# Folding the running maximum one bank sooner and turning it after three weighting steps

## The edit

`fold_tops` folds the halves of `tops` after bank 4 instead of after bank 5. `last_tops` then folds bank 5 directly into `tops_q` as two blocks of 256 columns, and the piece of 65 keys as before. The negated maximum is taken on VectorE ahead of the second statistics of batch b-2. TensorE turns the maximum behind three instead of six weighting chunks and spreads it behind ten instead of thirteen. The counts of the semaphore `max_step` follow.

```diff
+    STEPS = PAIRS + 2
...
             def keep_tops(b):
                 wait(act, "scores_done", PARTS * b + 1)
-                wait(act, "max_step", PARTS * (b - 1) + PAIRS)
+                wait(act, "max_step", STEPS * (b - 1) + PAIRS - 1)
...
+            def fold_tops(b):
+                wait(dve, "max_step", STEPS * b + PAIRS - 2)
+                dve.tensor_tensor(tops_q[:, :], tops[:, 0:T * 128], tops[:, T * 128:], ALU.max).then_inc(S["max_step"], 1)
+
             def last_tops(b):
-                wait(dve, "max_step", PARTS * b + PAIRS - 1)
-                dve.tensor_tensor(tops_q[:, :], tops[:, 0:T * 128], tops[:, T * 128:], ALU.max).then_inc(S["max_step"], 1)
+                for c in range(2):
+                    block = ps_s[:, (PAIRS - 1) * BANK + c * T * 128:(PAIRS - 1) * BANK + (c + 1) * T * 128]
+                    if c == 0:
+                        wait(dve, "scores_done", PARTS * b + PAIRS)
+                    wait(dve, "max_step", STEPS * b + PAIRS - 1 + c)
+                    dve.tensor_tensor(tops_q[:, :], block, tops_q[:, :], ALU.max).then_inc(S["max_step"], 1)
                 wait(dve, "scores_done", PARTS * b + PARTS)
-                wait(dve, "max_step", PARTS * b + PAIRS)
+                wait(dve, "max_step", STEPS * b + PAIRS + 1)
                 dve.tensor_tensor(tops_q[0:KR, :], ps_last[0:KR, :], tops_q[0:KR, :], ALU.max).then_inc(S["max_step"], 1)
...
                     more_tops(b, 4)
-                    more_tops(b, 5)
+                    fold_tops(b)
                     last_tops(b)
+                    negated_max(b)
                 if has(-2):
                     statistics2(b - 2, par)
-                if has(0):
-                    negated_max(b)
...
                 if has(-1):
-                    weigh(b - 1, earlier, 1 - par, 0, range(0, 6))
+                    weigh(b - 1, earlier, 1 - par, 0, range(0, 3))
                 if has(0):
                     turn_max(b)
                 if starting(b):
                     idle(ps_o, 2 * FILL)
                 if has(-1):
-                    weigh(b - 1, earlier, 1 - par, 0, range(6, KC))
+                    weigh(b - 1, earlier, 1 - par, 0, range(3, 10))
                 if has(0):
                     spread(b)
                 if starting(b):
                     idle(ps_o, 3 * FILL)
                 if has(-1):
+                    weigh(b - 1, earlier, 1 - par, 0, range(10, KC))
                     weigh(b - 1, earlier, 1 - par, 1, range(KC))
```

More of the change, by code:

```diff
@@ L720, in more_tops @@
                 else:
-                    wait(dve, "max_step", PARTS * b + k - 1)
+                    wait(dve, "max_step", STEPS * b + k - 1)
                 dve.tensor_tensor(tops[:, :], ps_s[:, k * BANK:(k + 1) * BANK], tops[:, :], ALU.max).then_inc(S["max_step"], 1)
+            def fold_tops(b):
+                wait(dve, "max_step", STEPS * b + PAIRS - 2)
+                dve.tensor_tensor(tops_q[:, :], tops[:, 0:T * 128], tops[:, T * 128:], ALU.max).then_inc(S["max_step"], 1)
             def last_tops(b):
-                wait(dve, "max_step", PARTS * b + PAIRS - 1)
-                dve.tensor_tensor(tops_q[:, :], tops[:, 0:T * 128], tops[:, T * 128:], ALU.max).then_inc(S["max_step"], 1)
+                for c in range(2):
[4 more added lines that the diff above has]
+                    dve.tensor_tensor(tops_q[:, :], block, tops_q[:, :], ALU.max).then_inc(S["max_step"], 1)
                 wait(dve, "scores_done", PARTS * b + PARTS)
-                wait(dve, "max_step", PARTS * b + PAIRS)
+                wait(dve, "max_step", STEPS * b + PAIRS + 1)
                 dve.tensor_tensor(tops_q[0:KR, :], ps_last[0:KR, :], tops_q[0:KR, :], ALU.max).then_inc(S["max_step"], 1)
@@ L1085, in turn_max @@
             def turn_max(b):
-                wait(pe, "max_step", PARTS * b + PARTS)
+                wait(pe, "max_step", STEPS * b + STEPS)
                 for t in range(T):
```

## What the kernel has to compute

```python
q = _layernorm(x)
kp = jnp.einsum('bsd,ed->bse', ctx, Wk)
vp = jnp.einsum('bsd,ed->bse', ctx, Wv) + bv
qp = jnp.einsum('bsd,ed->bse', q, Wq) + bq
scores = jnp.einsum('bqd,bkd->bqk', qp, kp) * scale
probs = jax.nn.softmax(scores, axis=-1)          # the maximum of each row is needed here
o = jnp.einsum('bqk,bkd->bqd', probs, vp)
x = x + jnp.tanh(g_xattn[0]) * (jnp.einsum('bqd,ed->bqe', o, Wo) + bo)
x = x + jnp.tanh(g_ffn[0]) * moe(_layernorm(x))  # 8 experts, one for each row, and a shared one
```

## The kernel as it stood

| what | value |
| --- | --- |
| median of three runs | 373.43 us |
| profiled execution, its own time | 371.81 us |
| its span in the trace | 370.0 us |
| TensorE matmul (PE), busy | 342.3 us, 93% |
| VectorE (DVE), busy | 264.6 us, 72% |
| ScalarE (ACT), busy | 195.0 us, 53% |
| GpSimd (POOL), busy | 176.1 us, 48% |
| mean granted TensorE clock | 0.986 |

### Its profile

How to read it: one execution, slowest core, us unless ns; L and a number is a source line. 1 busy time by engine, 2 the same in 40 slices (tenths; PEclk the granted TensorE clock), 3 DMA queues, 4 the chain that set the end, 5 groups by cost and what they waited for, 6 DMA issues and landing times.

```text
span 370.0 us, 8754 instructions
## 1 busy us (share of the span) xinstructions
PE 342.3 (93%) x2304; PEld 301.3 (81%) x2305; DVE 264.6 (72%) x788; ACT 195.0 (53%) x514; POOL 176.1 (48%) x312
## 2 busy tenths in 40 slices
PE   6888999999999999999999999988896999999995
PEld 5778899889888888888888888967775888888784
DVE  2767777887888888888888887762575666666445
ACT  2364586584764846648567476365130554555420
POOL 7411233555655556564565632424470365656640
PEclk9999999999999999999999999999699899999999
DMA  6970541733606426155162350303112232332175
GB/s 213 312 233 3 179 138 41 236 89 134 205 24 213 127 93 213 39 188 157 63 219 66 128 181 18 101 0 96 48 58 58 57 91 84 86 85 80 50 267 189
DMA packets 45612, 44.98 MB, mean 122 GB/s; under 512 B 3088, under 2 KB 40096, under 8 KB 45584
## 3 DMA queue, kind: packets, MB, share of 16 engines
q1 hardware_dynamic: 43312, 39.97, 34.8%
q0 software_dynamic: 2272, 4.67, 3.8%
HBM read 36.87 MB, written 7.76 MB: 121 GB/s over the span
## 4 chain that ended last, share of the span: by engine, by line
PE 55%; DVE 18%; issue 11%; ACT 7%; POOL 4%; DMA 2%; SPq 1%; DVEq 1%; ACTq 1%; POOLq 0%
PE ps_o L1106 12%; PE ps_s L1070 12%; DVE tops L722 5%; PE ps_s L1348 5%; PE ps_s L1320 3%; DVE tops_q L726 3%; PE ps_s L1322 3%; PE ps_s L1321 3%; PE ps_s L1335 2%; PE ps_q L1149 2%; DVE probs_t_all L744 2%; ACT probs_t_all L552 2%; POOL rstd L424 1%; PE ps_s L1155 1%; PE ps_q L1088 1%
## 5 line engine op out<-in xcount | busy, mean ns | idle before, releaser
L1070 PE MATMUL ps_s<-q_t,ctx_raw 128*128 128x256 f32 x384 | 100.6, 383 | 1.4 <-ACT q_t L529 1.1
L1106 PE MATMUL ps_o<-ctx_rows_all,probs_t_all 128*128 128x129 f32 (+1 forms) x832 | 100.4, 274 | 0.0
L1106 PEld LDWEIGHTS ps_o<-ctx_rows_all,probs_t_all 128*128 128x128 f32 (+1 forms) x832 | 97.8, 191 | 1.8 <-issue 0.3
L1070 PEld LDWEIGHTS ps_s<-q_t,ctx_raw 128*128 128x128 f32 x384 | 66.3, 190 | 7.2 <-issue 1.7
L722 DVE TENSOR_TENSOR tops<-ps_s,tops 128x512 f32<-128x512 f32 x80 | 55.1, 689 | 10.4 <-PE ps_s L1070 5.1
L744 DVE TENSOR_TENSOR probs_t_all<-ps_s,less_max 128x512 f32<-128x512 f32 x96 | 58.7, 677 | 0.0
L552 ACT ACTIVATE probs_t_all<-probs_t_all 128x512 f32<-128x512 f32 x96 | 56.3, 623 | 0.4 <-DVE probs_t_all L744 0.4
L509 POOL DMA_INDIRECT token_y<-y_sorted,numbers x39 | 37.3, 958 | 35.6 <-DVE y_sorted L1004 18.8
L474 POOL DMA_INDIRECT sorted_x<-xs,row_new x32 | 33.0, 1032 | 35.0 <-DVE row_new L811 29.3
L563 ACT ACTIVATE spread_max<-ident,neg_max 128x128 fp32r<-128x128 f32 x32 | 11.1, 394 | 54.6 <-DVE neg_max L734 54.6
L685 ACT ACTIVATE ctx_raw<-ps_s 128x256 f32<-128x256 f32 x39 | 15.0, 384 | 28.8 <-PE ps_s L1322 28.8
(11 more groups left out here) (166 smaller groups left out, 674.4 us busy)
## 6 DMA issues: line engine op xcount, KB each, us to landing
ctx_raw<-ctx_t SPq DMA_DIRECT2D x16, 800.5 KB, 6.3
ctx_rows_all<-ctx_n SPq DMA_DIRECT2D x16, 768.0 KB
x_sorted<-sorted_x SPq DMA_DIRECT2D x39, 64.5 KB
w_raw<-expert_gu SPq DMA_DIRECT2D x8, 256.0 KB, 5.0
probs_t_all<-token_y SPq DMA_DIRECT2D x4, 512.0 KB, 7.0
out<-X SPq DMA_DIRECT2D x7, 256.0 KB, 2.9
X<-x SPq DMA_DIRECT2D x1, 1536.0 KB, 9.3
token_y<-y_sorted,numbers POOLq DMA_INDIRECT x39, 2.2
```

The source lines that it names most:

```text
L1070: last = pe.matmul(ps_s[:, c * T * 128:(c + 1) * T * 128], ctx_raw[par][:, c * 128:(c + 1) * 128], q_t[par][:, :], start=True, stop=True)
L1106: last = pe.matmul(ps_o[:, t * A:(t + 1) * A], probs_t[par][0:n, c, t, :], ctx_rows[par][0:n, c, :], start=(c == 0), stop=(c == KC - 1))
```

## On the chip

The edit cost 2.2% of the run time.

With the change the kernel took 382.04 us (median of 4 runs, 381.06 to 382.77) against 373.80 us in the runs beside it: 8.2 us longer, a ratio of 1.022 with a 95% interval of 1.0187 to 1.0252. The profiled execution took 381.82 us, its span is 379.9 us.

A forecast was written before the change was run, and what follows sets the result against it. A loop over TensorE and VectorE (scores, running maximum, turn, spread, weighting, next scores) was taken to set the end. Five early steps at 0.8 us and ten at 1.1 us make 15 us: 388 us, range 379 to 394.

The forecast's parts named there:

- the early turn: TensorE reaches the maximum's turn three chunks (0.75 us) sooner, waits that long more; next scores come 0.75 us later.
- the late statistics: VectorE's statistics of batch b-2 start about 1.2 us later, delaying ScalarE's normalization; a step grows by up to 1.4 us.
- a step's loss: Growth per attention step: five early steps at 0.8 us and ten at 1.1 us, between the two bounds.
- the price of the fold: On VectorE the fold moves at the same price; with bank 5 in blocks, maximum ready 0.0 to 0.3 us later.
- the unlikely other side: Fold leaves its slow overlap, VectorE's loop shortens 0.45 us in ten steps, about 369 us; faster by over 0.5%: 0.08.
- 1.1 us was forecast: Growth of each of ten later attention steps, between the two bounds.
- 15 us was forecast: Total growth over 15 attention steps: five early at 0.8 us and ten at 1.1 us.
- the forecast of 0.8 us: Growth of each of five early attention steps, between the two bounds.

## Looking back

### Why the prediction was right, and where its size was off

The prediction was 388 us, 379 to 394, slower; the kernel took 382.04 us against 373.80. The direction held, and both mechanisms that it named, the early turn and the late statistics, are real. The main cause of the loss is the order on VectorE, which alone costs 12.0 us, of which the fold, now shorter, gives 3.2 us back: the second statistics moved behind the negated maximum, and so behind the turn (TensorE's transposes of the maximum), and ScalarE, whose queue for the next step begins with the normalization that needs them, waits for them.

**The order alone costs as much as the whole change.** With the fold alone the kernel took 369.87 us; with the fold and the negated maximum ahead of the statistics, the turn in its old place, 381.89 us, which is 12.0 us more and what the whole change took (382.04). The statistics were foreseen to start about 1.2 us later; in the steps read they started 0.82 us behind the start of the turn instead of 0.14 us ahead of it, 0.96 us later, and ScalarE's wait ahead of the normalization grew from 0.16 to 1.28 us. That the way leads over ScalarE's queue is shown by a run that changed only ScalarE: with the normalization moved behind two exponentials the kernel with the fold and the changed order fell from 381.89 to 373.10 us, while the same move cost 4.2 us on the kernel with the fold alone (374.03). With that move the order on VectorE costs nothing.

**The early turn would cost by itself, but is hidden here.** The prediction held that TensorE, reaching the turn three chunks (0.75 us) sooner, simply waits there, as the maximum is not ready. So it was: with the fold and the early turn, and the statistics in their old place, the kernel took 377.48 us, 7.6 us over the fold alone, with 12.7 us of waiting at the turn. The cost was less than 0.75 us a step, 0.66 in an early one (14.88 us from turn to turn after 14.22) and 0.29 in a middle one (15.09 after 14.80). But putting the turn back in the changed kernel won nothing (381.89 against 382.04 us): the 0.7 us left the turn and stood again at the product for the places (which counts for each row its place at its expert, and waits for ScalarE), whose wait grew from 0.67 to 1.34 us in the traces. From a turn to the next places there are two ways, TensorE's own queue and the one over VectorE, GpSimd and ScalarE; the later one sets the step. The change lengthened both, so the losses of 12.0 and 7.6 us do not add up: together they are 12.2 us (382.04 against 369.87). The prediction allowed for this by taking a step's loss between the two, 0.8 and 1.4 us, and not their sum.

**The term with the wrong sign is the price of the fold.** The prediction said that the fold moves at the same price and that the maximum comes 0.0 to 0.3 us later after the scores. Alone, the fold ahead of bank 5 with that bank in two blocks made the kernel 3.2 us faster (369.87 against 373.11 us, ratio 0.9917, 0.9890 to 0.9945). The median fold had taken 872 ns and now took 425 ns, so the chain that ends in the maximum became shorter and not longer: from places to the next turn 7.05 us instead of 7.47 us in the middle steps. The prediction named this case and its 0.45 us, but only as the unlikely other side; it should have stood in the sum with the opposite sign. A middle step then came to 15.75 us after 15.21 us, 0.54 us more, where 1.1 us was forecast; over the fold alone (14.80 us) it is 0.95 us. From the first turn to the last, 15 steps, the trace after is 8.4 us longer than the one before and 12.2 us longer than the one with the fold alone, where 15 us was forecast. So 3.8 of the 6.6 us that are missing are the fold, and the other 2.8 us are steps sized too large: over the fold alone the first grew by 0.01 us and the last ten by 0.7 to 1.0 us. In an early step, where the fold had been short before (0.42 us), the forecast of 0.8 us came out: 14.99 us from turn to turn after 14.11 us. That was in part luck, since 0.8 us was close to the price of the early turn and this step took 14.98 us with the turn put back, too.

**Why the fold became short.** It was slow because GpSimd's addition of the bias fell on the same time. In the kernel before, with nothing changed but that addition moved behind the next GpSimd work, every fold took 424 to 427 ns in its old place and the kernel 369.13 us against 373.44. The new place of the fold did the same by putting it one bank, 0.7 us, sooner. The Trainium skill says on the page "SBUF — State Buffer", section "Who interferes with whom", that a tensor-tensor operation of VectorE with both inputs in SBUF contends with a GpSimd instruction that reads SBUF; the fold is such an operation, and its 0.91 us beside the addition and 0.42 us away from it agree. The blocks, one input of which is in PSUM, took 0.42 us each in every step of the changed kernel.

### What to carry to other kernels

An operation on one engine is moved for the sake of one consumer, but every other consumer of what now stands behind it is moved as well: look up where the result of the displaced work goes, and whether it heads an in-order queue there. Bringing a filler's wait forward gains only if the awaited result is ready sooner; otherwise the wait grows by what was taken from in front of it. Where two ways lead to the same point, undoing one of two harmful moves can show nothing, so they are tested from the side where both are undone; and an operation whose own duration varies twofold in one trace (424 to 912 ns here) has a neighbour worth finding before its price is carried to a new place.

### What the runs showed of the hardware

The fold's stretch did not line up with the records. In the kernel before a fold ran from 132.43 to 133.34 us and the addition from 132.96 to 133.92, so by the records the fold began 0.53 us ahead of the operation that made it slow, and at 0.42 us it would have ended before it. The moved addition, and not the overlap in the records, is what shows the cause. Both operations were longer beside each other: the fold took 0.91 instead of 0.42 us, the addition 0.96 instead of 0.74 us. A fold that lay wholly under the record of a GpSimd scatter (0.96 us), in the kernel with the addition moved, took 0.42 us. And with the fold alone the addition (132.16 to 132.90 us) lay beside VectorE's maximum over the piece of 65 keys (132.25 to 132.67 us), which has one input in PSUM: neither was longer than elsewhere, 0.74 and 0.42 us.

In the profiled execution of the changed kernel with the turn put back behind six chunks, one middle step took 17.42 us instead of 15.6 to 15.8 us. TensorE waited 1.34 us until 146.88 us, worked on at full clock, and from 148.6 us the granted clock was 0.53 for 3.6 us, about the lower of its two levels (1.2 and 2.4 GHz). The stretches before, in and behind the dip (columns: stretch, its length, busy time and instructions of TensorE, of its weight loads, of VectorE, ScalarE and GpSimd, then granted clock, DMA share, GB/s):

```profile
144.00:148.00 4.00, 2.66 (x18) 2.06 (x16) 2.56 (x9) 3.78 (x10) 3.17 (x8) 1.00 0.83 223
148.60:152.20 3.60, 3.60 (x13) 3.13 (x12) 1.96 (x7) 1.06 (x4) 1.75 (x3) 0.53 0.59 235
152.20:160.00 7.80, 7.73 (x61) 7.18 (x60) 5.89 (x18) 2.95 (x8) 2.76 (x6) 1.00 0.04 12
```

Other steps of that execution had waits of 1.24 to 1.35 us and no such dip; what tells them apart stays open.
